# A sparse-row autoencoder on one core: from the second tile on, x loaded in three transfers a tile where it was two

## The chip, the cores and the metric

One NeuronCore of a Trainium2 chip runs the kernel. The metric is the device time in microseconds of one execution; three runs of the kernel before took 209.27 to 209.82 us, median 209.29.

## What is computed

```python
# x: 1024 x 10202 float32; w: 10202 x 32; b: 32
h = sigmoid(x @ w + b)       # 1024 x 32
y = sigmoid(h @ w.T)         # 1024 x 10202
```

x is read once (41.8 MB) and y written once (41.8 MB); w is 1.3 MB. Everything is float32.

## The kernel before

The 1024 rows are 8 **tiles** of 128 rows. The 10202 columns of a tile are 5 **chunks** of 2048 columns (the last one is moved back so that it ends at the last column; 2010 of its columns are new). A chunk is 4 **rounds** of four 128x128 blocks. x and y each have two tile buffers in SBUF, chosen by `parity`, the tile's number modulo 2.

What each engine does with a chunk:

- **TensorE (PE)**, line 318 on. `turn` (L326) waits for the chunk's part of x, transposes its 16 blocks against the identity into PSUM (L348), 4 to a bank, and counts `round_turned` up by one for each round. `add` (L351) multiplies the turned blocks with w into `sum_ps` (L355). `decode` (L366) makes 4 matmuls of h with w's columns (L374) into `logit_ps`. `chunk_step` (L378) strings them together: turn chunk c of tile t, add chunk c - 1, and decode chunk c - 1 of tile t - 1. So while tile t is read and summed, tile t - 1 is decoded. PE executes its instructions in the order in which they are written.
- **VectorE (DVE)** copies each turned round from PSUM to SBUF (L273).
- **ScalarE (ACT)** takes the sigmoid of the logits into `y_sb` (L217), and from its own queue issues the stores of y (L197).
- **SyncE (SP)** issues the loads of x (L143 for the first tile, L161 for the second, L139 for the others).

The transfers are cut by `MOVES = [0, 3]` (L40): chunks 0 to 2 in one transfer (128 rows of 6144 columns, 24 KB each, 3072 KB in all), chunks 3 and 4 in another (rows of 4058 columns, 16 KB each, 2029 KB). This holds for the stores of y of all tiles, and for the loads of x from the third tile (t = 2) on. The first tile is loaded in five transfers of a chunk each, with the three parts of w among them, and the second in three: chunk 0, chunks 1 and 2, chunks 3 and 4 (`SECOND`, L41).

What sets the order of the loads: SP issues those of the first two tiles at once. Then `tile_step` (L145) waits for each transfer of tile t until PE has turned all its chunks (`round_turned`), and issues the same transfer of tile t + 2 into the freed columns. PE waits for a transfer's semaphore where its first chunk is turned (`c in MOVES`, L334).

What sets the order of the stores: `store` (L192) is called behind the first sigmoid of the next chunk, and issues chunks 0 to 2 when chunk 3 is under way, chunks 3 and 4 when chunk 0 of the next tile is. Before it writes chunk 0 or chunk 3 of a buffer again, ACT waits for the store of two tiles earlier (L209).

The loads and the stores are on two queues, called q1 (SP's) and q10 (ACT's) in the profile; both are served by the core's 16 DMA engines. A transfer of 128 rows gives each of them 8 rows.

Of the kernel before, what the change touches and what calls it, by code (L numbers as in the profile page):

```python
# [5 lines left out]
def rec_autoencoder(nc: bass.Bass, x: bass.AP, w: bass.AP, b: bass.AP, y: bass.AP):  # L6
# [15 lines left out]
    ROWS, V = x.shape  # L22
# [6 lines left out]
    ROUNDS = BLOCKS // ROUND  # L29
    CHUNK_ROUNDS = 4  # L30
    CHUNK_BLOCKS = CHUNK_ROUNDS * ROUND
    CHUNK = CHUNK_BLOCKS * P
    CHUNKS = ROUNDS // CHUNK_ROUNDS
# [4 lines left out]
    EARLY = ROUNDS // 2  # L38
    WARM = 16
    MOVES = [0, 3]  # L40
    SECOND = [slice(0, 1), slice(1, 3), slice(3, 5)]  # L41
    W_FIRST = 2
    LATE = 1
    assert D == 32 and BLOCKS % (ROUND * CHUNK_ROUNDS) == 0 and TILES % 2 == 0 and TILES >= 4
# [2 lines left out]
    x_tiles = x.rearrange("(t p) v -> t p v", p=P)  # L47
    y_tiles = y.rearrange("(t p) v -> t p v", p=P)

    def chunk_cols(c):  # L50

        start = min(c * CHUNK, V - CHUNK)
        return slice(start, start + CHUNK)

    def move_cols(k):

        return slice(MOVES[k] * CHUNK, V if k + 1 == len(MOVES) else MOVES[k + 1] * CHUNK)

    def move_stop(k):

        return CHUNKS if k + 1 == len(MOVES) else MOVES[k + 1]

    ctx = ExitStack()
    with ctx:
        def sb(name, shape, dt=f32):
            return ctx.enter_context(nc.sbuf_tensor(name, shape, dt))
# [4 lines left out]
        def sem(name):  # L71
            return ctx.enter_context(nc.semaphore(name))

        x_sb = sb("x_sb", [P, 2, CHUNKS * CHUNK])
# [28 lines left out]
        pool_step = sem("pool_step")  # L103

        x_first = [sem(f"x_first{i}") for i in range(CHUNKS)]
        x_second = [sem(f"x_second{i}") for i in range(len(SECOND))]
        x_loaded = [sem(f"x_loaded{i}") for i in range(2 * len(MOVES))]
        round_turned = sem("round_turned")
        round_copied = sem("round_copied")
        round_copied_act = sem("round_copied_act")  # L110
# [14 lines left out]
        def early(t):  # L125

            return isinstance(t, int) and t == 0
# [7 lines left out]
        @block.sync  # L135
        def _(sp):
            def load(t, parity, k):
                cols = move_cols(k)
                sp.dma_start(x_sb[:, parity, cols], x_tiles[t, :, cols]).then_inc(x_loaded[parity * len(MOVES) + k], 16)  # L139

            def load_first(c):
                cols = slice(c * CHUNK, min(V, (c + 1) * CHUNK))
                sp.dma_start(x_sb[:, 0, cols], x_tiles[0, :, cols]).then_inc(x_first[c], 16)  # L143

            def tile_step(t, parity):  # L145
                for k in range(len(MOVES)):
                    sp.wait_ge(round_turned, ROUNDS * t + move_stop(k) * CHUNK_ROUNDS)
                    load(t + 2, parity, k)

            load_first(0)  # L150
            load_first(1)
            sp.dma_start(w_part[:, 0:W_FIRST, :], w_rows[:, 0:W_FIRST, :]).then_inc(w_loaded, 16)  # L152
            load_first(2)
            sp.dma_start(w_part[:, W_FIRST:, :], w_rows[:, W_FIRST:, :]).then_inc(w_more_loaded, 16)  # L154
            sp.dma_start(w_sb[:, CHUNKS - 1, :, :].rearrange("p m d -> p (m d)"), w_end_rows  # L155
                         ).then_inc(w_end_loaded, 16)
            load_first(3)
            load_first(4)
            for k, chunks in enumerate(SECOND):
                cols = slice(chunks.start * CHUNK, min(V, chunks.stop * CHUNK))  # L160
                sp.dma_start(x_sb[:, 1, cols], x_tiles[1, :, cols]).then_inc(x_second[k], 16)  # L161
            with sp.Fori(0, (TILES - 2) // 2) as i:
                for e in range(2):
                    tile_step(2 * i + e, e)
            for each in stored:
                sp.wait_ge(each, 16 * TILES // 2)
# [152 lines left out]
        def _(pe):  # L319
            def wait_copied(t, r):  # L320
                if early(t) and r % 2:
                    pe.wait_ge(round_copied_act, r // 2 + 1)
                else:
                    pe.wait_ge(round_copied, copies_done(t, r))

            def turn(t, parity, use, c, started):  # L326

                if early(t):
                    pe.wait_ge(x_first[c], 16)
                elif isinstance(t, int) and t == 1:  # L330
                    for k, chunks in enumerate(SECOND):
                        if c == chunks.start:
                            pe.wait_ge(x_second[k], 16)
                elif c in MOVES:  # L334
                    pe.wait_ge(x_loaded[parity * len(MOVES) + MOVES.index(c)], 16 * use)
                blocks = x_sb[:, parity, chunk_cols(c)].rearrange("r (p m) -> r m p", p=P)
                for r in range(c * CHUNK_ROUNDS, (c + 1) * CHUNK_ROUNDS):
                    bank = turn_ps[r % TURN_BANKS]

                    if r >= TURN_BANKS:  # L340
                        wait_copied(t, r - TURN_BANKS)
                    elif started and r < 2:
                        wait_copied(t - 1, ROUNDS + r - 2)
                    elif started:
                        wait_copied(t - 1, ROUNDS - TURN_BANKS)
                    for j in range(ROUND):
                        m = r % CHUNK_ROUNDS * ROUND + j
                        ins = nc.tensor.transpose(bank[:, j * P:(j + 1) * P], blocks[:, m, :], ident[:, :])  # L348
                    ins.then_inc(round_turned, 1)

            def add(t, parity, c):  # L351
                for r in range(c * CHUNK_ROUNDS, (c + 1) * CHUNK_ROUNDS):
                    wait_copied(t, r)
                    for j in range(ROUND):
                        ins = nc.tensor.matmul(sum_ps[j * D:(j + 1) * D, 0:P],  # L355
                                               w_sb[:, c, r % CHUNK_ROUNDS * ROUND + j, :],
                                               turned[:, (parity * ROUNDS + r) % TURNED, j * P:(j + 1) * P],
                                               start=(r == 0), stop=(r == ROUNDS - 1))
                    ins.then_inc(round_summed, 1)

            def add_quarters(t):
                pe.wait_ge(quarters_copied, t + 1)
                nc.tensor.matmul(sum_ps[:, P:2 * P], same_d[:, :], quarters[:, :],  # L363
                                 start=True, stop=True).then_inc(sum_ready, 1)

            def decode(t, parity, c, first, logits=logit_ps, behind=0):  # L366

                if c == 0:
                    pe.wait_ge(h_ready, t + 1)
                if not first:  # L370
                    pe.wait_ge(probs_ready, EVACS * (CHUNKS * t + c - behind))
                for g in range(G):
                    at = slice(g * D, (g + 1) * D)
                    ins = nc.tensor.matmul(logits[:, g * BANK:(g + 1) * BANK], h_sb[at, parity, :], w_cols[at, c, :],  # L374
                                           start=True, stop=True)
                ins.then_inc(logits_ready, 1)

            def chunk_step(t, parity, use, c, decodes_late):  # L378
                if c == 1:
                    add_quarters(t - 1)  # L380
                turn(t, parity, use, c, True)
                if c == 0:
                    add(t - 1, 1 - parity, CHUNKS - 1)
                    if decodes_late:
                        decode(t - 2, parity, CHUNKS - 1, False)
                elif c == 1:

                    pe.wait_ge(h_ready, t)
                    add(t, parity, 0)
                else:  # L390
                    add(t, parity, c - 1)
# [5 lines left out]
            for c in range(CHUNKS):  # L397
                turn(0, 0, None, c, False)
                if c == 1:
                    pe.wait_ge(w_loaded, 16)  # L400
                if c == W_FIRST + 1:
                    pe.wait_ge(w_more_loaded, 16)
                if c >= 1:
                    add(0, 0, c - 1)
            pe.wait_ge(w_end_trimmed, 2)
            pe.wait_ge(consts_ready, 1)
            for c in range(CHUNKS):
                chunk_step(1, 1, None, c, False)
                if c >= LATE:
                    pe.wait_ge(w_cols_ready, c - LATE + 1)  # L410
                    decode(0, 0, c - LATE, c == LATE)
            pe.wait_ge(w_cols_ready, CHUNKS)
            with pe.Fori(0, (TILES - 2) // 2) as i:
                for e in range(2):
                    t = 2 * i + 2 + e
                    for c in range(CHUNKS):
                        chunk_step(t, e, i + 1, c, True)
                        if c >= LATE:
                            decode(t - 1, 1 - e, c - LATE, False)
            last = (TILES - 1) % 2  # L420
# [31 lines left out]
```

## Time and profile before

| | |
|---|---|
| median of 3 runs | 209.29 us |
| the profiled execution, its own time | 209.14 us |
| span of the profile (first to last instruction) | 207.3 us |
| granted TensorE clock, mean of the span | 0.954 |
| PE busy | 178.2 us (86%) |
| VectorE busy | 101.2 us (49%) |
| ScalarE busy | 86.5 us (42%) |
| moved by DMA | 85.06 MB, 410 GB/s over the span |
| loads of x by line 139 | 12 (6 of 3072 KB, 6 of 2029 KB) |
| stores of y by line 197 | 16 (8 of 3072 KB, 8 of 2029 KB) |

All times in the rows are of the profiled execution and count from the span's start, which is why the last store lands at 206.9 and the time is 209.14. "Busy" of PE is modelled for pipelined matmuls. In a list of DMA issues, the last figure is the time from the issue of a transfer until its semaphore is complete, so it contains the time in which the transfer stood in its queue behind others.

### The profile page before, as it was taken

The page shows a single profiled execution, that of the slowest core. Times are in us where ns is not written, and L with a number is a line of the kernel's source. Part 1 is how long each engine was busy: PE and PEld are TensorE (multiplying, and loading weights), DVE is VectorE, ACT ScalarE, POOL GpSimd, SP SyncE. Part 2 cuts the span into 40 slices and gives each one's busy share as a digit, 9 for nine tenths or more (in the row PEclk, how much of TensorE's full clock was granted, in tenths as well). Part 3 has the DMA queues.
Part 4 walks back from the last instruction along what each step waited for, and adds up shares of the span by engine and source line. Part 5 has one row for each costly group of instructions (what it writes and reads, how often), then busy time and mean ns, then how long its engine had stood idle before and what let it go on. Part 6 is the DMA issues. An engine that isn't in the chain of part 4 may idle for free.

```text
span 207.3 us, 5479 instructions
## 1 busy us (share of the span) xinstructions
PE 178.2 (86%) x2272; PEld 130.2 (63%) x2272; DVE 101.2 (49%) x166; ACT 86.5 (42%) x100; POOL 2.1 (1%) x12
## 2 busy tenths in 40 slices
PE   7885989999999999999999999999999999662000
PEld 6865777766777677776677767777677776310000
DVE  0461966655566545665466654666446664000000
ACT  2331303333653345534454434544354533698000
POOL 4000000000000000000000000000000000000000
PEclk9996999999999999999999999999999999999555
DMA  6999999999999999999999999999999999999990
GB/s 223 425 409 434 423 425 447 411 439 404 435 418 435 428 425 420 427 411 442 431 423 436 417 428 436 425 432 431 422 433 423 439 441 406 424 405 451 412 385 25
DMA packets 5893, 85.06 MB, mean 410 GB/s; under 512 B 633, under 2 KB 633, under 8 KB 1401
## 3 DMA queue, kind: packets, MB, share of 16 engines
q1 hardware_dynamic: 3568, 43.10, 49.5%
q10 hardware_dynamic: 2312, 41.79, 47.3%
q8 instruction: 9, 0.15, 0.3%
q14 instruction: 4, 0.02, 0.0%
HBM read 43.10 MB, written 41.79 MB: 409 GB/s over the span
## 4 chain that ended last, share of the span: by engine, by line
PE 77%; DMA 7%; ACT 5%; SPq 1%; issue 1%; DVE 0%; ACTq 0%; DVEq 0%
PE work_ps L348 39%; PE logit_ps L374 18%; PE work_ps L355 18%; DMA x_sb<-in_r_x_dram 7%; ACT y_sb L217 5%; PE work_ps L363 2%; SPq L143 1%; SPq L155 0%; SPq L154 0%; SPq L152 0%; ACTq L197 0%; ACT h_sb L230 0%; DVE w_sb L307 0%; DVE quarters L279 0%; DVE w_sb L308 0%
## 5 line engine op out<-in xcount | busy, mean ns | idle before, releaser
L273 DVE COPY turned<-work_ps 128x512 f32<-128x512 f32 x150 | 93.8, 683 | 73.5 <-PE work_ps L348 73.3
L348 PEld LDWEIGHTS work_ps<-ident,x_sb 128*128 128x128 f32 x640 | 80.1, 196 | 30.0 <-issue 20.7
L217 ACT ACTIVATE y_sb<-logit_ps 128x1024 f32<-128x1024 f32 x74 | 71.8, 1025 | 63.4 <-PE logit_ps L374 61.2
L348 PE MATMUL work_ps<-ident,x_sb 128*128 128x128 f32 x640 | 90.5, 292 | 4.4 <-DMA x_sb<-in_r_x_dram 3.6
L374 PE MATMUL logit_ps<-w_cols,h_sb 32*128 32x512 f32 x296 | 42.2, 640 | 2.3 <-ACT y_sb L217 2.3
L355 PE MATMUL work_ps<-turned,w_sb 128*32 128x128 f32 x1280 | 43.2, 276 | 0.0
L355 PEld LDWEIGHTS work_ps<-turned,w_sb 128*32 128x32 f32 x1280 | 32.5, 109 | 5.5 <-issue 0.8
L374 PEld LDWEIGHTS logit_ps<-w_cols,h_sb 32*128 32x128 f32 x296 | 11.6, 183 | 11.0 <-issue 6.7
L230 ACT ACTIVATE h_sb<-work_ps,bias 128x128 f32<-128x128 f32 x8 | 2.9, 368 | 23.5 <-PE work_ps L363 23.5
L205 ACT COPY turned<-work_ps 128x512 f32<-128x512 f32 x10 | 5.9, 586 | 15.1 <-PE work_ps L348 15.1
L363 PEld LDWEIGHTS work_ps<-quarters,same_d 128*128 128x128 f32 x16 | 2.4, 188 | 6.0 <-DVE quarters L279 5.2
L217 ACT ACTIVATE y_sb<-work_ps 128x1024 f32<-128x1024 f32 x6 | 6.0, 1094 | 0.0
L374 PE MATMUL work_ps<-w_cols,h_sb 32*128 32x512 f32 x24 | 3.4, 638 | 1.9 <-ACT y_sb L217 1.4
L396 PE MATMUL work_ps<-ident 128*128 128x128 f32 x16 | 3.7, 424 | 1.5 <-POOL ident L178 1.5
L284 DVE STREAM_TRANSPOSE w_cols<-w_sb 128x512 f32<-128x512 f32 x5 | 4.9, 1029 | 0.0
L363 PE MATMUL work_ps<-quarters,same_d 128*128 128x128 f32 x16 | 3.9, 326 | 0.4 <-DVE quarters L279 0.4
L396 PEld LDWEIGHTS work_ps<-ident 128*128 128x128 f32 x16 | 3.3, 226 | 1.5 <-POOL ident L178 1.5
L279 DVE COPY quarters<-work_ps 128x128 f32<-128x128 f32 x8 | 2.3, 292 | 2.8 <-PE work_ps L355 2.1
L374 PEld LDWEIGHTS work_ps<-w_cols,h_sb 32*128 32x128 f32 x24 | 1.0, 183 | 3.7 <-ACT y_sb L217 3.0
L246 ACT ACT_TABLE_LOAD x1 | 1.3, 1283 | 2.7 <-issue 2.7
L184 POOL TENSOR_SCALAR_AFFINE_SELECT same_d<-same_d 128x128 f32<-128x128 f32 x4 | 1.2, 308 | 0.6
L307 DVE MEMSET w_sb<- 2x320 f32 x1 | 0.3, 325 | 0.1
(11 smaller groups left out, 1.8 us busy)
## 6 DMA issues: line engine op xcount, KB each, us to landing
out_dram<-y_sb ACTq DMA_DIRECT2D x8, 3072.0 KB, 21.4
x_sb<-in_r_x_dram SPq DMA_DIRECT2D x6, 3072.0 KB, 23.8
out_dram<-y_sb ACTq DMA_DIRECT2D x8, 2029.0 KB, 22.3
x_sb<-in_r_x_dram SPq DMA_DIRECT2D x7, 2029.0 KB, 25.5
x_sb<-in_r_x_dram SPq DMA_DIRECT2D x5, 1024.0 KB, 9.9
x_sb<-in_r_x_dram SPq DMA_DIRECT2D x1, 2048.0 KB, 22.2
w_sb<-in_L_rec_w_dram SPq DMA_DIRECT2D x2, 512.0 KB, 9.2
x_sb<-in_r_x_dram SPq DMA_DIRECT2D x1, 1005.0 KB, 15.8
```

What stands on the lines that cost most here:

```text
L143: sp.dma_start(x_sb[:, 0, cols], x_tiles[0, :, cols]).then_inc(x_first[c], 16)
L205: nc.scalar.copy(turned[:, r % TURNED, :], turn_ps[r % TURN_BANKS][:, :]).then_inc(round_copied_act, 1)
L217: nc.scalar.activation(cols[:, e * per:(e + 1) * per, :], logits[:, e * per * BANK:(e + 1) * per * BANK].rearrange("p (g v) -> p g v", v=B ...
L230: nc.scalar.activation(h_sb[:, parity, :], sum_ps[:, P:2 * P], ACT.Sigmoid, bias=bias[:, 0:1]).then_inc(h_ready, 1)
L273: nc.vector.tensor_copy(turned[:, slot, :], bank[:, :]).then_inc(round_copied, 1)
L279: nc.vector.tensor_copy(quarters[:, :], sum_ps[:, 0:P]).then_inc(quarters_copied, 1)
L284: nc.vector.transpose(w_cols[:, c, :].rearrange("k (i m) -> k m i", i=D), w_sb[:, c, :, :]).then_inc(w_cols_ready, 1)
L348: ins = nc.tensor.transpose(bank[:, j * P:(j + 1) * P], blocks[:, m, :], ident[:, :])
L355: ins = nc.tensor.matmul(sum_ps[j * D:(j + 1) * D, 0:P], w_sb[:, c, r % CHUNK_ROUNDS * ROUND + j, :], turned[:, (parity * ROUNDS + r) % TU ...
L363: nc.tensor.matmul(sum_ps[:, P:2 * P], same_d[:, :], quarters[:, :], start=True, stop=True).then_inc(sum_ready, 1)
L374: ins = nc.tensor.matmul(logits[:, g * BANK:(g + 1) * BANK], h_sb[at, parity, :], w_cols[at, c, :], start=True, stop=True)
L396: nc.tensor.transpose(turn_ps[0][:, 0:P], ident[:, :], ident[:, :])
```

## The change

From the third tile on, x is loaded in three transfers a tile, cut as the second tile's already were: chunk 0 (1024 KB), chunks 1 and 2 (2048 KB), chunks 3 and 4 (2029 KB). `X_MOVES = [0, 1, 3]` takes the place of `SECOND`, and the helpers `move_cols` and `move_stop` take the list as an argument. SP issues the load of chunk 0 when chunk 0 of the tile two before has been turned, and no longer when chunk 2 has; the loads of chunks 1 and 2 and of chunks 3 and 4 are issued at the same points as before. PE waits at chunks 0, 1 and 3. The second tile uses the same semaphores as the others, so the count that is waited for is one higher for the odd tiles. The stores of y keep `MOVES = [0, 3]`.

```diff
--- before.py
+++ after.py
@@ -38,7 +38,7 @@
     EARLY = ROUNDS // 2
     WARM = 16
     MOVES = [0, 3]
-    SECOND = [slice(0, 1), slice(1, 3), slice(3, 5)]
+    X_MOVES = [0, 1, 3]
     W_FIRST = 2
     LATE = 1
     assert D == 32 and BLOCKS % (ROUND * CHUNK_ROUNDS) == 0 and TILES % 2 == 0 and TILES >= 4
@@ -52,13 +52,13 @@
         start = min(c * CHUNK, V - CHUNK)
         return slice(start, start + CHUNK)
 
-    def move_cols(k):
-
-        return slice(MOVES[k] * CHUNK, V if k + 1 == len(MOVES) else MOVES[k + 1] * CHUNK)
-
-    def move_stop(k):
-
-        return CHUNKS if k + 1 == len(MOVES) else MOVES[k + 1]
+    def move_cols(k, moves=MOVES):
+
+        return slice(moves[k] * CHUNK, V if k + 1 == len(moves) else moves[k + 1] * CHUNK)
+
+    def move_stop(k, moves=MOVES):
+
+        return CHUNKS if k + 1 == len(moves) else moves[k + 1]
 
     ctx = ExitStack()
     with ctx:
@@ -103,8 +103,7 @@
         pool_step = sem("pool_step")
 
         x_first = [sem(f"x_first{i}") for i in range(CHUNKS)]
-        x_second = [sem(f"x_second{i}") for i in range(len(SECOND))]
-        x_loaded = [sem(f"x_loaded{i}") for i in range(2 * len(MOVES))]
+        x_loaded = [sem(f"x_loaded{i}") for i in range(2 * len(X_MOVES))]
         round_turned = sem("round_turned")
         round_copied = sem("round_copied")
         round_copied_act = sem("round_copied_act")
@@ -135,16 +134,17 @@
         @block.sync
         def _(sp):
             def load(t, parity, k):
-                cols = move_cols(k)
-                sp.dma_start(x_sb[:, parity, cols], x_tiles[t, :, cols]).then_inc(x_loaded[parity * len(MOVES) + k], 16)
+                cols = move_cols(k, X_MOVES)
+                sp.dma_start(x_sb[:, parity, cols], x_tiles[t, :, cols]
+                             ).then_inc(x_loaded[parity * len(X_MOVES) + k], 16)
 
             def load_first(c):
                 cols = slice(c * CHUNK, min(V, (c + 1) * CHUNK))
                 sp.dma_start(x_sb[:, 0, cols], x_tiles[0, :, cols]).then_inc(x_first[c], 16)
 
             def tile_step(t, parity):
-                for k in range(len(MOVES)):
-                    sp.wait_ge(round_turned, ROUNDS * t + move_stop(k) * CHUNK_ROUNDS)
+                for k in range(len(X_MOVES)):
+                    sp.wait_ge(round_turned, ROUNDS * t + move_stop(k, X_MOVES) * CHUNK_ROUNDS)
                     load(t + 2, parity, k)
 
             load_first(0)
@@ -156,9 +156,8 @@
                          ).then_inc(w_end_loaded, 16)
             load_first(3)
             load_first(4)
-            for k, chunks in enumerate(SECOND):
-                cols = slice(chunks.start * CHUNK, min(V, chunks.stop * CHUNK))
-                sp.dma_start(x_sb[:, 1, cols], x_tiles[1, :, cols]).then_inc(x_second[k], 16)
+            for k in range(len(X_MOVES)):
+                load(1, 1, k)
             with sp.Fori(0, (TILES - 2) // 2) as i:
                 for e in range(2):
                     tile_step(2 * i + e, e)
@@ -327,12 +326,8 @@
 
                 if early(t):
                     pe.wait_ge(x_first[c], 16)
-                elif isinstance(t, int) and t == 1:
-                    for k, chunks in enumerate(SECOND):
-                        if c == chunks.start:
-                            pe.wait_ge(x_second[k], 16)
-                elif c in MOVES:
-                    pe.wait_ge(x_loaded[parity * len(MOVES) + MOVES.index(c)], 16 * use)
+                elif c in X_MOVES:
+                    pe.wait_ge(x_loaded[parity * len(X_MOVES) + X_MOVES.index(c)], 16 * use)
                 blocks = x_sb[:, parity, chunk_cols(c)].rearrange("r (p m) -> r m p", p=P)
                 for r in range(c * CHUNK_ROUNDS, (c + 1) * CHUNK_ROUNDS):
                     bank = turn_ps[r % TURN_BANKS]
@@ -405,7 +400,7 @@
             pe.wait_ge(w_end_trimmed, 2)
             pe.wait_ge(consts_ready, 1)
             for c in range(CHUNKS):
-                chunk_step(1, 1, None, c, False)
+                chunk_step(1, 1, 1, c, False)
                 if c >= LATE:
                     pe.wait_ge(w_cols_ready, c - LATE + 1)
                     decode(0, 0, c - LATE, c == LATE)
@@ -414,7 +409,7 @@
                 for e in range(2):
                     t = 2 * i + 2 + e
                     for c in range(CHUNKS):
-                        chunk_step(t, e, i + 1, c, True)
+                        chunk_step(t, e, i + 1 + e, c, True)
                         if c >= LATE:
                             decode(t - 1, 1 - e, c - LATE, False)
             last = (TILES - 1) % 2
```

SP's queue, in its loop over two tiles: before, the two loads of the first of them (L139), each behind its wait for turned rounds.

```order
L139 ISA [waits round_turned]
L139 DMA x_sb<-in_r_x_dram 128x6144
L147 REGISTER_ALU
L139 ISA [waits round_turned]
L139 DMA x_sb<-in_r_x_dram 128x4058
```

With the change, three loads in the same place (L138 there).

```order
L138 ISA [waits round_turned]
L138 DMA x_sb<-in_r_x_dram 128x2048
L147 REGISTER_ALU
L138 ISA [waits round_turned]
L138 DMA x_sb<-in_r_x_dram 128x4096
L147 REGISTER_ALU
L138 ISA [waits round_turned]
L138 DMA x_sb<-in_r_x_dram 128x4058
```

The 6144-column load has become one of 2048 columns and one of 4096, each behind a wait of its own; the 4058-column load stands where it stood.

PE's queue at the start of chunk 1 in the loop (even tile): before, from the last decode of chunk 0's step to the first turns.

```order
L374 MATMUL logit_ps<-w_cols,h_sb 128x512 [waits probs_ready]
L374 MATMUL logit_ps<-w_cols,h_sb 128x512 x3
L363 MATMUL work_ps<-quarters,same_d 128x128 [waits quarters_copied]
L324 REGISTER_ALU
L348 MATMUL work_ps<-ident,x_sb 128x128 [waits round_copied]
L348 MATMUL work_ps<-ident,x_sb 128x128 x3
```

With the change.

```order
L369 MATMUL logit_ps<-w_cols,h_sb 128x512 [waits probs_ready]
L369 MATMUL logit_ps<-w_cols,h_sb 128x512 x3
L358 MATMUL work_ps<-quarters,same_d 128x128 [waits quarters_copied]
L323 REGISTER_ALU [waits x_loaded1]
L343 MATMUL work_ps<-ident,x_sb 128x128 [waits round_copied]
L343 MATMUL work_ps<-ident,x_sb 128x128 x3
```

The register instruction ahead of chunk 1's turns now waits for a load of x; no instruction of PE has moved.

## Rows read from the trace of the kernel before

**Rows 1.** The page: the span, the engines, all DMA packets.
```profile
span 207.3 us, 5479 instructions
...
PE 178.2 (86%) x2272; PEld 130.2 (63%) x2272; DVE 101.2 (49%) x166; ACT 86.5 (42%) x100; POOL 2.1 (1%) x12
...
DMA packets 5893, 85.06 MB, mean 410 GB/s; under 512 B 633, under 2 KB 633, under 8 KB 1401
```

**Rows 2.** Windows: length, five engines' busy us, granted PE clock, DMA share, GB/s.
```profile
100.00:120.00 20.00, 20.00 (x275) 14.53 (x274) 12.38 (x21) 9.01 (x11) 0.00 (x0) 1.00 1.01 429
200.00:202.00 2.00, 0.00 (x0) 0.00 (x0) 0.00 (x0) 0.00 (x0) 0.00 (x0) 0.50 0.83 353
202.00:204.00 2.00, 0.00 (x0) 0.00 (x0) 0.00 (x0) 0.00 (x0) 0.00 (x0) 0.50 0.12 49
```

**Rows 3.** DMA queues from 66 to 76 us, then all packets from 52 to 160.
```profile
q1 hardware_dynamic: 119, 2.47, 58.3%
q10 hardware_dynamic: 118, 1.79, 42.1%
...
DMA packets 2540, 46.27 MB, mean 428 GB/s; under 512 B 271, under 2 KB 271, under 8 KB 271
```

**Rows 4.** Line 143, the first tile's loads: who waited for it (us, times), landing.
```profile
  PE work_ps L348: 3.6, 3
...
DMA to landing us min/median/max: 4.9/9.9/15.8
```

**Rows 5.** Waits of SP's queue: us in total, times, longest us.
```profile
SPq L139 <- PE work_ps L348: 116.2, 12, 12.5
```

**Rows 6.** Timeline of SP's queue: three loads of x (start us, us).
```profile
36.72 0.33 SPq L139 DMA_DIRECT2D x_sb<-in_r_x_dram  x1
...
122.83 0.33 SPq L139 DMA_DIRECT2D x_sb<-in_r_x_dram  x1
...
131.28 0.33 SPq L139 DMA_DIRECT2D x_sb<-in_r_x_dram  x1
```

**Rows 7.** DMA issues: the loads of rows 6, size and us to landing.
```profile
x_sb<-in_r_x_dram SPq DMA_DIRECT2D x1, 3072.0 KB, 17.2
...
x_sb<-in_r_x_dram SPq DMA_DIRECT2D x1, 3072.0 KB, 27.8
...
x_sb<-in_r_x_dram SPq DMA_DIRECT2D x1, 2029.0 KB, 31.5
```

**Rows 8.** Timeline of PE: the turns of tile 7's chunks 0 and 3.
```profile
154.65 2.30 PE L348 MATMUL work_ps<-ident,x_sb 128*128 128x128 f32 x16
...
167.72 2.21 PE L348 MATMUL work_ps<-ident,x_sb 128*128 128x128 f32 x16
```

**Rows 9.** Timeline of ACT's queue: six stores, from tile 4's first on.
```profile
133.46 0.34 ACTq L197 DMA_DIRECT2D out_dram<-y_sb  x1
...
142.32 0.34 ACTq L197 DMA_DIRECT2D out_dram<-y_sb  x1
...
155.00 0.34 ACTq L197 DMA_DIRECT2D out_dram<-y_sb  x1
...
164.10 0.34 ACTq L197 DMA_DIRECT2D out_dram<-y_sb  x1
...
176.52 0.34 ACTq L197 DMA_DIRECT2D out_dram<-y_sb  x1
...
191.28 0.34 ACTq L197 DMA_DIRECT2D out_dram<-y_sb  x1
```

**Rows 10.** DMA issues: the first, fourth, fifth and sixth of rows 9, to landing.
```profile
out_dram<-y_sb ACTq DMA_DIRECT2D x1, 3072.0 KB, 30.3
...
out_dram<-y_sb ACTq DMA_DIRECT2D x1, 2029.0 KB, 18.1
...
out_dram<-y_sb ACTq DMA_DIRECT2D x1, 3072.0 KB, 13.2
...
out_dram<-y_sb ACTq DMA_DIRECT2D x1, 2029.0 KB, 15.6
```


## The prediction, made before the changed kernel ran

> **What bounds the kernel now.** I read the DMA rates first, because the page puts PE at 86% of the span and the transfers at nearly all of it [rows 1]. 85.06 MB pass in 207.3 us. In the window table the 16 engines are fully busy in the middle of the run (share 1.01, 429 GB/s) and nearly so until 202 us [rows 2]. The reader is to see two limits side by side there: TensorE is busy all 20 us of a middle window, and so are the DMA engines. Then I read how the two queues share the engines. SP's queue (q1) holds the loads of x, ACT's queue (q10) the stores of y. Between 66 and 76 us a load with rows of 24 KB runs against a store with rows of 16 KB: 119 packets moved 2.47 MB and 118 packets moved 1.79 MB [rows 3]. So the queues take turns **row by row**: one row of x, one row of y, whatever the size of each. An equal split of bytes would have given 2.13 MB to each. The share of the engines that a queue gets thus hangs on how many bytes its rows have. That is what the change touches: it cuts three-chunk rows into rows of one and of two chunks.
>
> The waits come third. PE's waits on x, 3.6 us in 3 waits, are all waits for line 143, the first tile's five separate loads [rows 4]; no later load is late. SP waits 116.2 us for turned rounds [rows 5], so six more issues, 0.33 us each [rows 6], cost its queue nothing.
>
> Last, the lead of the loads. Tile 3's three-chunk load is issued at 36.72 and lands 17.2 later, at 53.9; tile 7's is issued at 122.83 and lands 27.8 later, at 150.6 [rows 6, 7]. The issues go at PE's pace, (122.83 - 36.72)/4 = 21.5 us a tile, the landings at (150.6 - 53.9)/4 = 24.2 us a tile. The loads lose 2.7 us a tile. At tile 7 little is left: its first chunk is turned from 154.65 and the last transfer lands at 131.28 + 31.5 = 162.8, against 167.72 when chunk 3 is turned [rows 6 to 8]. The margin is **4.9 us**.
>
> **The change, part by part.** Services are at 428 GB/s [rows 3]: one chunk (1.05 MB) 2.45 us, two chunks of 2048 columns 4.90, the last two (2029 KB, 2.08 MB) 4.85, three chunks 7.35. A tile's loads and a tile's stores are 12.2 us each, before and after.
>
> 1. Tile 1's three loads keep sizes and order and only change semaphores: 0.
>
> 2. Tiles 2 to 7: the load of chunk 0 goes out two chunks of PE's work earlier, chunks 1 to 4 when they did. The queue of loads is never empty where this happens (in the middle both queues move rows without a gap), so an earlier issue moves no byte earlier: 0. Only chunk 0's semaphore comes earlier. Six more transfers are issued by SP, which has the time: 0. PE gets one more wait a tile, at chunk 1; what stands behind it are the turns of chunk 1, then every add and decode, and through these ACT's stores.
>
> 3. The turns of the queues. Each of the 16 engines serves 8 rows of a 128-row transfer. Before, a tile has 16 load rows and 16 store rows per engine, which keeps the two in step: load and store advance together, 24.2 us a tile, and both queues stay full. After, it has **24 load rows and 16 store rows**. While one tile of x is read, one and a half tiles of y could be written. But y is made at one tile in 21.5 us, so the stores catch up with ACT and are then served as they come; the loads get what is left, 21.5 - 12.2 = 9.3 us of service in each 21.5 where a tile needs 12.2, or a tile in 28.2 us. The lead goes faster than before.
>
> Where does the last load end? Before, it lands at 162.8, beside the first store of tile 4 at 133.46 + 30.3 = 163.8 [rows 9, 10]; the engines have then served all loads and four and a half tiles of stores. After, the service before that point also holds what the stores have gained. Tile 4's second store was issued at 142.32, twenty microseconds before; it will be through: +4.85. Tile 5's first store is issued at 155.00. As long as 8 load rows are left when it starts, its rows go in among them; the last load transfer alone has 8, so this holds for any start before about 162.8. All but its last row precede the last load row: 7/8 of 7.35, +6.4. So the last load lands at 162.8 + 4.85 + 6.4 = **174.1**, and PE, ready at 167.72, stands for **6.4 us** in sum over the last tile or two.
>
> The bounds: if tile 5's store gets nothing before the last load, it lands at 167.7 and PE stands for 0. If the two-chunk load before it is the late one (at 158.5, 162.8 - 158.5 + 4.85 = 9.2 us of loads are left, 4.3 of them, or 7 rows, in front of the last load; each goes with a 24 KB row of y, 0.61 + 0.92 us a pair, so 10.7, landing at 169.2 against its turn near 159.4, one 4.2 us chunk and a short wait after 154.65), PE stands for 9.8. I take 6.4, since PE's own delay also delays the store that does the harm.
>
> 4. What a delay of PE costs at the end. The stores at the end are still queued: tile 5's second lands at 164.10 + 18.1 = 182.2, and tile 6's first, issued at 176.52, at 189.7, so right behind it [rows 9, 10]. Alone it would need its service and the overhead of a lone transfer. The nearest row is the first load of the kernel, 1024 KB in 4.9 us, 2.5 over its service [rows 4]. So it could land at 176.52 + 7.35 + 2.5 = 186.4, and the slack is **3.4 us**; what follows (the last lands at 191.28 + 15.6 = 206.9) keeps its distance behind it, since those stores have more. A delay of 6.4 leaves 6.4 - 3.4 = **+3.0 us**: DMA engines that are full today stand idle near 180 us, because the loads were served too late and the stores too early. The bounds give 0 and +6.4.
>
> Sum: 209.14 (the profiled execution, span 207.3) + 3.0 = 212.1. The median of the runs is 209.29, 0.15 higher: 212.3.
>
> A rule that speaks against the change in another way: the chunk-0 transfer is 1024 KB, and rows show that such boundaries cost nothing here, as 428 GB/s hold across all loads and stores from 52 to 160 us [rows 3]. The Trainium skill, DMA: Bandwidth & Descriptors, Anatomy of one DMA — SWDGE (gpsimd) path, gives each DMA of that path a fixed cost of about 2.0 us beside its bytes. If it held for SP's queue too and were not hidden, six more would by that rule make an estimated 12 us; the trace disagrees where a queue is full.
>
> **The rivals.**
> - *No change.* The shift stays within the slack: PE is late by less than 3.4 us, or the stores don't get ahead, as when a queue that has run empty needs some rows' time to get back into the turns (that would hand the loads back several us a tile). For it: margins of 4.9 and 3.4 us must both be used up. Against: the count of packets in rows 3. Time 209.3.
> - *Faster.* The engines don't end together: from 200 to 202 us they still move 353 GB/s, from 202 to 204 only 49 [rows 2], yet the last store lands at 206.9, so a few lag. Shorter x rows could even out who lags. From the point where the lagging engines gain over 0.6 us it counts. If all lag went, the end would come near 202 + 0.5, 4.4 us sooner; half of that gives 207.1. Against: the rows of y, which are the only ones at the end, stay as they are.
> - *Slower by the boundaries.* Each added transfer costs what a lone one does over its service, 6 x 2.5 = 15 us: 224. Against: rows 3, as said. The rule of the skill named above is of this kind.
> - That the change doesn't do what it says: the order of SP's instructions shows three loads a tile; nothing is left to this.
>
> **How the numbers follow.** A measurement of this kernel tells about 0.3% (0.6 us) from no change. My forecast, loads starved by row turns and slower, 70%: 212.3, its own range 210 to 216. No change 22%. Faster 5%. Boundaries 3%. So slower 0.73, same 0.22, faster 0.05. The range takes in the no-change case below and the bound of +6.4 above: 209.0 to 216.0; left out are most of the faster case, the boundaries, and the edges of the main one, within 2 in 10.
>
> **What would show it.** Right: in a middle window q1 still has as many packets as q10 while both are full, but fewer bytes; stores land sooner after their issue than the 30.3 us of tile 4's first; the three-chunk pace of 24.2 us a tile becomes about 28 for the loads' landings; PE has waits on x in tiles 6 or 7, some 6 us; the last load lands near 174; the DMA share falls below 1 for some us around 180; the last store is issued near 197. The single claims fall separately: if q1's packets outnumber q10's, step 3 is wrong though loads may still be late; if PE is late and the end isn't, step 4's slack was too small a figure. Wrong as a whole: loads that land as before or sooner, no wait of PE on x after the first tile, or a DMA share of 1 up to 200 us with an earlier end.

## The result, and the profile after

The changed kernel takes 216.53 us (216.27 to 218.82, 4 runs) against 209.28 before: ratio 1.036, 95% interval 1.033 to 1.039, slower by 7.25 us. The forecast was 212.3 and slower; the sign held, the size is more than twice the forecast, and 216.53 lies above the range. The profiled execution took 216.50, its span 214.7. One of the four executions of run 2 below fell in a slower state and is left out of its time.

The page (span, engines, DMA packets, the shares of the chain that ended last), to set beside [rows 1]:

```profile
span 214.7 us, 5506 instructions
...
PE 181.0 (84%) x2272; PEld 131.3 (61%) x2272; DVE 101.9 (47%) x166; ACT 86.5 (40%) x100; POOL 2.1 (1%) x12
...
DMA packets 6756, 85.06 MB, mean 396 GB/s; under 512 B 728, under 2 KB 728, under 8 KB 1496
...
DMA 46%; PE 38%; ACT 5%; SPq 2%; issue 1%; DVE 1%; ACTq 0%; DVEq 0%
```

The same bytes go through in more and smaller packets, and the chain of waits now leads through loads of x for 46% of the span (7% before).

The two DMA queues (packets, MB, share of the engines), from 90 to 100 us, where mostly 24 KB rows of y run against mostly 8 KB rows of x, and below it PE's waits on x (us in total, times, longest):

```profile
q10 hardware_dynamic: 143, 2.95, 69.1%
q1 hardware_dynamic: 144, 1.31, 31.2%
```

```profile
PE work_ps L343 <- DMA x_sb<-in_r_x_dram: 11.6, 8, 4.0
```

Equal counts, as in [rows 3], and now 69% of the engines for the stores. PE waits 11.6 us on x where it waited 3.6 [rows 4].

SP's queue and the landings of its loads: tile 3's two-chunk load, tile 7's, and tile 7's last. They answer to [rows 6, 7]; the landings stand in the second fence in the same order.

```profile
34.69 0.33 SPq L138 DMA_DIRECT2D x_sb<-in_r_x_dram  x1
...
122.11 0.33 SPq L138 DMA_DIRECT2D x_sb<-in_r_x_dram  x1
...
135.59 0.33 SPq L138 DMA_DIRECT2D x_sb<-in_r_x_dram  x1
```

```profile
x_sb<-in_r_x_dram SPq DMA_DIRECT2D x1, 2048.0 KB, 21.8
...
x_sb<-in_r_x_dram SPq DMA_DIRECT2D x1, 2048.0 KB, 45.5
...
x_sb<-in_r_x_dram SPq DMA_DIRECT2D x1, 2029.0 KB, 41.6
```

The two-chunk loads land at 56.5 and 167.6, (167.6 - 56.5)/4 = 27.8 us a tile. The last load lands at 177.2.

The timeline of PE: the three long waits on x (in brackets), and what follows the last of them. Then the same two turns of tile 7, chunks 1 and 2, in the kernel before.

```profile
115.41 2.30 PE L343 MATMUL work_ps<-ident,x_sb 128*128 128x128 f32 x16 [1.02 <-DMA x_sb<-in_r_x_dram]
...
127.59 2.74 PE L343 MATMUL work_ps<-ident,x_sb 128*128 128x128 f32 x16 [3.57 <-DMA x_sb<-in_r_x_dram]
...
167.74 3.68 PE L343 MATMUL work_ps<-ident,x_sb 128*128 128x128 f32 x16 [3.98 <-DMA x_sb<-in_r_x_dram]
171.35 1.93 PE L350 MATMUL work_ps<-turned,w_sb 128*32 128x128 f32 x32
173.21 1.14 PE L369 MATMUL logit_ps<-w_cols,h_sb 32*128 32x512 f32 x8
174.28 2.21 PE L343 MATMUL work_ps<-ident,x_sb 128*128 128x128 f32 x16
...
178.51 2.22 PE L343 MATMUL work_ps<-ident,x_sb 128*128 128x128 f32 x16
```

```profile
159.28 2.20 PE L348 MATMUL work_ps<-ident,x_sb 128*128 128x128 f32 x16
...
163.49 2.21 PE L348 MATMUL work_ps<-ident,x_sb 128*128 128x128 f32 x16
```

Chunk 1 of tile 7 is turned 167.74 - 159.28 = 8.46 us later than before. Then it goes slowly: 6.54 us to the next turn where it took 4.21, another 2.33. The windows say why (the columns are those of [rows 2]: the last three figures are the granted clock, the DMA share and GB/s):

```profile
164.00:168.00 4.00, 0.26 (x1) 0.26 (x2) 0.00 (x0) 2.00 (x3) 0.00 (x0) 0.79 1.02 437
168.00:172.00 4.00, 4.00 (x30) 3.61 (x33) 2.62 (x4) 0.00 (x0) 0.00 (x0) 0.50 1.01 431
172.00:176.00 4.00, 4.00 (x47) 2.73 (x38) 1.11 (x3) 1.58 (x2) 0.00 (x0) 0.86 0.30 124
176.00:180.00 4.00, 4.00 (x56) 2.86 (x55) 2.26 (x5) 1.71 (x3) 0.00 (x0) 1.00 1.05 446
180.00:187.00 7.00, 7.00 (x106) 4.77 (x106) 4.23 (x7) 2.52 (x3) 0.00 (x0) 1.00 0.03 9
187.00:205.00 18.00, 8.31 (x86) 2.98 (x82) 0.29 (x1) 13.29 (x15) 0.00 (x0) 0.97 0.97 410
```

While PE waited, its granted clock fell to 0.50, the lower of its two levels (1.2 GHz), and stayed there while it turned the chunk. The loss itself shows in the DMA engines: from 172 to 176 us they are at a share of 0.30 and from 180 to 187 at 0.03, since the loads are in, or all but in, and no store is ready. In the kernel before they are full from 180 to 187:

```profile
180.00:187.00 7.00, 4.56 (x32) 1.28 (x32) 0.00 (x0) 7.00 (x9) 0.00 (x0) 1.00 1.00 428
```

These gaps make 4 x 0.70 + 7 x 0.97 = 9.6 us, more than the 7.4 by which the end moved. Part comes back at the end, where the 16 engines now finish closer together. The last 8 us of the span, before and with the change:

```profile
199.30:207.30 8.00, 0.00 (x0) 0.00 (x0) 0.00 (x0) 0.00 (x0) 0.00 (x0) 0.50 0.35 148
```

```profile
206.70:214.70 8.00, 0.00 (x0) 0.00 (x0) 0.00 (x0) 0.00 (x0) 0.00 (x0) 0.50 0.73 312
```

That is 5.2 us idle before and 2.2 now.

Three stores, tile 5's first, tile 6's first and the last, with their landings; they answer to [rows 9, 10].

```profile
159.31 0.34 ACTq L196 DMA_DIRECT2D out_dram<-y_sb  x1
...
187.31 0.34 ACTq L196 DMA_DIRECT2D out_dram<-y_sb  x1
...
202.07 0.34 ACTq L196 DMA_DIRECT2D out_dram<-y_sb  x1
```

```profile
out_dram<-y_sb ACTq DMA_DIRECT2D x1, 3072.0 KB, 16.1
...
out_dram<-y_sb ACTq DMA_DIRECT2D x1, 3072.0 KB, 9.9
...
out_dram<-y_sb ACTq DMA_DIRECT2D x1, 2029.0 KB, 12.2
```

Tile 6's first store is issued 10.8 us later than before (187.31 against 176.52), and lands 9.9 us after that at 197.2, 7.5 later than before; the last lands at 214.3, 7.4 later.

### The profile page after: what moved, and what is told of

It reads as the page before. It is cut to its first block, busy times and chain, and to the rows that moved or that the text cites. A ratio compares the mean times of both kernels' runs of the same rounds, so it can differ in the third digit from the quotient of the medians.

```text
span 214.7 us, 5506 instructions
## 1 busy us (share of the span) xinstructions
PE 181.0 (84%) x2272; PEld 131.3 (61%) x2272; DVE 101.9 (47%) x166; ACT 86.5 (40%) x100; POOL 2.1 (1%) x12
## 4 chain that ended last, share of the span: by engine, by line
DMA 46%; PE 38%; ACT 5%; SPq 2%; issue 1%; DVE 1%; ACTq 0%; DVEq 0%
DMA x_sb<-in_r_x_dram 46%; PE work_ps L343 20%; PE logit_ps L369 9%; PE work_ps L350 8%; ACT y_sb L216 5%; SPq L143 1%; PE work_ps L358 1%; DVE w_cols L283 0%; DVE turned L272 0%; SPq L155 0%; SPq L154 0%; SPq L152 0%; ACTq L196 0%; ACT h_sb L229 0%; DVE w_sb L306 0%
## 5 line engine op out<-in xcount | busy, mean ns | idle before, releaser
L343 PE MATMUL work_ps<-ident,x_sb 128*128 128x128 f32 x640 | 91.1, 293 | 12.4 <-DMA x_sb<-in_r_x_dram 11.6
L350 PE MATMUL work_ps<-turned,w_sb 128*32 128x128 f32 x1280 | 44.9, 283 | 0.0
L350 PEld LDWEIGHTS work_ps<-turned,w_sb 128*32 128x32 f32 x1280 | 33.6, 112 | 6.1 <-issue 1.1
L369 PEld LDWEIGHTS logit_ps<-w_cols,h_sb 32*128 32x128 f32 x296 | 11.6, 183 | 11.4 <-issue 7.1
```

The costliest lines, as they stand in the source:

```text
L350: ins = nc.tensor.matmul(sum_ps[j * D:(j + 1) * D, 0:P], w_sb[:, c, r % CHUNK_ROUNDS * ROUND + j, :], turned[:, (parity * ROUNDS + r) % TU ...
```

## The experiments

The theory to test is called that of turns: the queues take turns by row, and 24 load rows against 16 store rows starve the loads. Its rivals: the added transfers cost time of their own (fixed costs), and chunk 0's load harms because it is issued earlier (earlier issue). The ratios are to the kernel before, with 95% intervals.

**1. The stores cut in three as well.** In the change:

```diff
-    MOVES = [0, 3]
+    MOVES = [0, 1, 3]
     X_MOVES = [0, 1, 3]
```

> The change, with the stores of y cut in three as well (24 load rows and 24 store rows a tile and DMA engine, 22 transfers more in all than before). Turns theory: the queues are in step again, loads land at one tile in 24.2 us, PE has no wait on x after the first tile, time back to about 209.3 (208.5 to 210.5). Rival, fixed costs: each added transfer costs time of its own, so this is slower than the change's 216.5 by as much again for its 8 added stores (6 added loads cost 7.2, so 1.2 each: 226). Rival, earlier issue: chunk 0's load goes out early as in the change, so the time stays near 216.

210.38 us, 1.0057 (1.0040 to 1.0073). The change's 7.25 us are gone but for 1.1, with eight more transfers than the change has (14 more than the kernel before; the expectation's 22 is a miscount). From 66 to 76 us:

```profile
q1 hardware_dynamic: 227, 2.14, 50.6%
q10 hardware_dynamic: 226, 2.13, 50.4%
```

With rows of the same sizes on both sides, equal counts are equal bytes. The loads land at 24.9 us a tile, the last at 169.0. One part of the expectation missed: PE still waits for a load in tile 7, for 1.78 us, and turns that chunk in 3.25 us in place of 2.2. Fixed costs and earlier issue both fall: with 14 transfers more than the kernel before, the time is 1.1 us longer (1.5 at the interval's end), that wait and all, so some 0.1 us each at most.

**2. Chunk 0's load issued late.** In the change:

```diff
-                    sp.wait_ge(round_turned, ROUNDS * t + move_stop(k, X_MOVES) * CHUNK_ROUNDS)
+                    sp.wait_ge(round_turned, ROUNDS * t + max(move_stop(k, X_MOVES), 3) * CHUNK_ROUNDS)
```

> The change, but chunk 0's load is issued only when chunk 2 is turned, together with that of chunks 1 and 2, so at the point where the kernel before issued its three-chunk load. Turns theory: the cut makes the time, not the point of issue: 216.5 (215 to 218). Rival, earlier issue: back to 209.3. Rival, fixed costs: 216.5, as the number of transfers is the same.

215.27 us, 1.0281 (1.0251 to 1.0310). The cut alone, with before's points of issue, makes 5.9 of the 7.25 us. It is faster than the change (1.0334 to 1.0392) by 1.3 us. PE's long waits fall at the same chunks as in the change, 3.72 us in tile 5 and 4.07 in tile 7. Tile 6's first store goes out at 186.77, 0.5 us sooner than in the change, and takes 9.2 us to land where that took 9.9. So 0.5 us of the 1.3 come through PE, and the rest lies behind the issue of that store; what makes it was not settled.

**3. Two transfers, cut elsewhere.** In the kernel before, for x alone (the helpers take the list, as in the change; tile 1 as before):

```diff
+    X_MOVES = [0, 2]
```

> The kernel before, with x of the third tile and later cut into chunks 0 and 1, and chunks 2 to 4: two transfers of 16 and 24 KB rows, the first issued a chunk earlier than before's first, the second with chunk 4. Turns theory: 16 load rows against 16 store rows, in step, about 209.3 (208.8 to 210.5), loads landing at 24.2 us a tile. Rival, earlier issue: above 211. Fixed costs: 209.3, as the number of transfers is that of before.

209.64 us, 1.0020 (1.0009 to 1.0032). A load issued a chunk earlier, but 16 rows against 16: no change that counts, and the last load lands at 163.4.

**4. A row in two pieces.** In the kernel before:

```diff
+                to, of = x_sb[:, parity, cols], x_tiles[t, :, cols]
+                if k == 0:
+                    to = to.rearrange("p (n v) -> p n v", n=2)[:, :, 0:3056]
+                    of = of.rearrange("p (n v) -> p n v", n=2)[:, :, 0:3056]
+                sp.dma_start(to, of).then_inc(x_loaded[parity * len(MOVES) + k], 16)
```

> The kernel before, with its two loads a tile, their points of issue and their semaphores, but each row of the three-chunk load is two pieces of 3056 columns (12 KB each; 32 of the 6144 columns are left out, 16 behind each piece). Turns theory, if the turn is by contiguous piece: 24 load pieces against 16 store rows as in the change, PE waits on x in the last tiles, time 213 to 218. If the turn is by transfer or by partition row, and the pieces of a row go together: 209.3. Fixed costs and earlier issue: 209.3.

216.86 us, 1.0355 (1.0335 to 1.0374): the change's loss, without one more transfer, wait or semaphore, and at the old points of issue. The kernel leaves out 32 of the 6144 columns of each such row. The last load lands at 176.9, in the change at 177.2. From 92 to 100 us, where both queues are full (from 90 to 92 one store ended and the next had hardly begun):

```profile
q10 hardware_dynamic: 97, 2.33, 68.1%
q1 hardware_dynamic: 95, 1.08, 32.0%
```

So the turn goes by contiguous piece, neither by transfer nor by partition row. This is the run that decides.

**5. Four loads a tile.** In the change:

```diff
-    X_MOVES = [0, 1, 3]
+    X_MOVES = [0, 1, 2, 3]
```

> The change with x cut in four (chunks 0, 1, 2, and 3 with 4): 32 load rows a tile and engine against 16 store rows, six transfers more. Turns theory with its floor (the stores are already served as they come, so the loads can't lose more than the stores use): about the change's time, 215 to 219, the last load landing near 177. A theory without the floor, in which the loads' share goes by the count of rows: well above 220. Fixed costs: 216.5 + 7 = 224.

219.06 us, 1.0482 (1.0437 to 1.0526), just above the range that went with the floor and below the two other forecasts. Eight rows more cost 2.5 us where the first eight cost 7.25, so most of the floor is there; the last load lands at 179.9, 2.7 later than in the change. It is now this load that PE stands for, 6.78 us, and tile 6's first store goes out at 190.51, 3.2 later than in the change. Tile 5's second store, issued at 168.7, ran before the load's end too; that this makes it late was only argued.

**6. The other way round.** In the kernel before, for the stores of y alone (their helpers and semaphores take the list):

```diff
+    Y_MOVES = [0, 1, 3]
```

> The kernel before, with the stores of y cut in three (chunk 0, chunks 1 and 2, chunks 3 and 4) and x left in two: 16 load rows against 24 store rows. Turns theory: the loads get more than half of the bytes, the last load lands before the 162.8 us of before, the stores lag and ACT waits for some, the DMA engines stay full to the end; 209.3 (208.5 to 211). Fixed costs: 8 added transfers, 209.3 + 9 = 218.

210.18 us, 1.0052 (1.0035 to 1.0069). Now the stores are the ones that starve: the last load lands at 148.2, 14.6 us earlier than before, and ACT waits for stores (us in total, times, longest):

```profile
ACT y_sb L219 <- DMA out_dram<-y_sb: 17.1, 4, 5.9
```

This starvation costs about 1 us, the loads' costs 7. Stores that lag leave work for the DMA engines when the loads are in: they are full from 160 to 170 us, at 0.94 from 170 to 180 and at 0.78 from 180 to 190, so not full to the end as expected, but without a gap like the change's.

**7 and 8. PE kept busy while it waits.** First a control: the change with PE's loop written out.

```diff
-            with pe.Fori(0, (TILES - 2) // 2) as i:
-                for e in range(2):
-                    t = 2 * i + 2 + e
+            for t in range(2, TILES):
+                e = t % 2
...
```

> The change with PE's loop over the tiles written out (a control for the next run, the same instructions). All theories: 216.5 (215.5 to 217.5), and PE's granted clock at 0.5 for some microseconds after each long wait on x, in tiles 5 and 7.

218.55 us, 1.0444 (1.0410 to 1.0478), 2 us above the change, which was not expected. The stores and the loads are the same; the long waits fell at other places (2.29 us in tile 5, 1.82 in tile 6, 4.42 at tile 7's last load), and each was followed by a halved clock. Why they moved was not settled. Then, with that loop:

```diff
+    FILL = {(5, 3): 26, (7, 1): 32}
...
+                if (t, c) in FILL:
+                    r = c * CHUNK_ROUNDS
+                    wait_copied(t, r - TURN_BANKS)
+                    for _ in range(FILL[t, c]):
+                        nc.tensor.transpose(turn_ps[r % TURN_BANKS][:, 0:P], ident[:, :], ident[:, :])
```

> The control, with 26 transposes of the identity (3.5 us at full clock) ahead of PE's wait on x at chunk 3 of tile 5 and 32 of them (4.3 us) at chunk 1 of tile 7, where PE waited 3.57 and 3.98 us. They write PSUM that the chunk's own turns write over. If the halved clock comes from PE's idleness and costs what the trace of the change suggests (2.3 us behind the wait of tile 7; what it costs in tile 5 is taken up by the later wait), the clock stays at 1.0 there and the time is 2.3 us below the control, about 214.2. If the clock doesn't matter for the end, or isn't set by idleness: 216.5.

216.55 us, 1.0352 (1.0283 to 1.0420): the change's own time, and 2.0 us below the control, with intervals that meet at their ends. The difference in the profiled executions doesn't come through PE. The last store of the control, and the last of this run, with their landings in the same order:

```profile
203.70 0.34 ACTq L196 DMA_DIRECT2D out_dram<-y_sb  x1
```

```profile
203.69 0.34 ACTq L197 DMA_DIRECT2D out_dram<-y_sb  x1
```

```profile
out_dram<-y_sb ACTq DMA_DIRECT2D x1, 2029.0 KB, 13.0
```

```profile
out_dram<-y_sb ACTq DMA_DIRECT2D x1, 2029.0 KB, 10.6
```

They are issued at the same time, and this run's lands 2.4 us sooner. So these traces don't put the 2.0 us down to the clock. The same window of the control and of this run, the latter with one more:

```profile
178.00:182.00 4.00, 3.24 (x15) 3.24 (x16) 1.76 (x3) 0.00 (x0) 0.00 (x0) 0.59 0.20 85
```

```profile
178.00:182.00 4.00, 2.51 (x31) 2.33 (x35) 1.76 (x3) 0.80 (x1) 0.00 (x0) 1.00 0.47 199
168.00:172.00 4.00, 3.85 (x57) 3.08 (x56) 2.48 (x4) 0.00 (x0) 0.00 (x0) 1.00 1.01 431
```

Tile 7's two-chunk load lands at 168.1, half a microsecond later than in the change. There PE stood for it and had a clock of 0.50 from 168 to 172 us; here the 32 transposes filled the time, and the clock is 1.00. That speaks for idleness as the cause, but doesn't show it: here the clock also stayed at 1.00 behind waits of 1.85 us (tile 6, chunk 3) and 2.69 us (the last load) that nothing filled, while the control's wait of 1.82 us at tile 6, chunk 3, was followed by a turn of 3.55 us. What the clock gave back was taken up by the next wait: chunk 3 of tile 7 is turned from 179.49, as the last load lands, and tile 6's first store goes out at 188.28, in the change at 187.31. The time is the 216.5 forecast for a clock that doesn't matter at the end, though the control that it was to be set against had moved.

**9 and 10. PE late, loads untouched.** In the kernel before, with N = 26 and N = 78:

```diff
             last = (TILES - 1) % 2
+            wait_copied(TILES - 1, ROUNDS - TURN_BANKS)
+            for _ in range(N):
+                nc.tensor.transpose(turn_ps[2][:, 0:P], ident[:, :], ident[:, :])
             add(TILES - 1, last, CHUNKS - 1)
```

> The kernel before, with its loads and stores as they are, and 26 transposes of the identity (3.1 us) on PE behind the last turns of tile 7, ahead of its last add; they write PSUM that is free. All that follows, the stores from tile 6's second on, is issued about 3.1 us later. Slack theory (step 4 of the prediction): these stores stand in a full queue; alone they would land 182.12 + 4.85 + 2.5 = 189.5 against 194.7 (slack 5.2), 187.61 + 7.35 + 2.5 = 197.5 against 202.0 (4.6), 191.28 + 7.35 = 198.6 against 206.9 (8.3); a delay of 3.1 us costs nothing: 209.3. Rival: PE's end sets the kernel's end, so +3.1: 212.4.

209.41 us, 1.0002 (0.9993 to 1.0012): nothing, as the slack has it. The test is weaker than meant, as the store behind the transposes went out at 183.00, only 0.9 us after before's 182.12.

> The same with 78 transposes (9.2 us). Slack theory: 9.2 less the smallest slack, 4.6, is +4.6: 213.9 (213.2 to 214.6), with the DMA share below 1 between about 184 and 192 us. Rival, PE's end sets the end: +9.2, 218.5. Rival, PE never matters: 209.3.

211.07 us, 1.0108 (1.0062 to 1.0155), +1.7 and not +4.6; all three forecasts missed. Its last stores, tile 6's second and tile 7's two, with the landings of the first two:

```profile
188.44 0.35 ACTq L197 DMA_DIRECT2D out_dram<-y_sb  x1
...
193.94 0.35 ACTq L197 DMA_DIRECT2D out_dram<-y_sb  x1
...
197.60 0.34 ACTq L197 DMA_DIRECT2D out_dram<-y_sb  x1
```

```profile
out_dram<-y_sb ACTq DMA_DIRECT2D x1, 2029.0 KB, 6.9
...
out_dram<-y_sb ACTq DMA_DIRECT2D x1, 3072.0 KB, 10.1
```

The last is issued at 197.60, 6.3 us after before's 191.28 and not 9.2. The transposes took 8.7 us, 1.05 of it in place of a wait for ACT that PE has there before, and this execution was 1.2 us ahead of before's profiled one (tile 6's first store at 175.29, not 176.52); that leaves 6.4. 6.3 less the slack of 4.6 is 1.7. The slack was right; the lateness put into it was not.

## Why the forecast had the sign and not the size

**What bounds the kernel, and the turns by row (steps 1 to 3, first half): right.** The counts of the queues are equal where both are full, at every mix of sizes; the pace of the loads was forecast at 28.2 us a tile and is 27.8 in the mean, 24.1 to 29.7 tile by tile; and tile 4's first store lands 15.4 us after its issue where it took 30.3 [rows 10]. Runs 1, 3, 4 and 6 show that the ratio of pieces is what counts. The Trainium skill, DMA: Bandwidth & Descriptors, Queues, rings and completion order, says that an engine takes turns between its queues packet by packet; the trace agrees, as the two queues pass equal numbers of packets, each a contiguous piece of 8 to 24 KB; run 4 shows that it is the piece that counts. The page puts a packet at about 9 to 17 descriptors; here, in the packet records of the kernel before from 66 to 74 us, nearly every row of x is followed on its engine by one row of y (83 of each in all), and the measurement decides.

**The earlier issue at nothing (step 2): right within 1.3 us**, by run 2, of which 0.5 come through PE. SP's cost of nothing is right too: SP waits 116.4 us for turned rounds, as before.

**Where the last load ends: near.** Forecast 174.1, measured 177.2. All of tile 5's first store was through before it (landed at 159.31 + 16.1 = 175.4), as the forecast had it but for one row. The other 3 us are not settled; from 172 to 176 us the DMA engines stand at 0.30, so most had nothing left while this load still had rows to move.

**How long PE stands (step 3, the 6.4 us): wrong, and this is the step that failed.** PE was to stand for the last load; that load landed 1.3 us before its turn at 178.51, and PE stood for the one before it. PE's lateness at the store that matters is 10.8 us. It is made of two terms:

- 8.46 us from the two-chunk load of tile 7, which landed at 167.6. I had this case as the upper bound (169.2 and 9.8 us, worked out from a time of 158.5 that no row gives), and set it aside for the last load alone, with the argument that PE's own delay would delay the harmful store. The delay came (tile 5's first store went out at 159.31, not 155.00), and the load was late all the same. A wait is to be looked for at each transfer, not at the last.
- 2.33 us from the halved clock behind the wait. This term was missing altogether. That the slower matmuls make the 2.33 us is read from the timeline; run 8 doesn't settle what they cost the kernel. By an estimate it is less than 2.33: at full clock PE would have come to chunk 3 of tile 7 at 167.74 + (167.72 - 159.28) = 176.2 and stood there until the last load landed at 177.2, so 178.51 - 177.2 = 1.3 us are the clock's alone. The term could have been read from before's profile, in a turn behind a wait on the fourth load of tile 0 that took 3.44 us where others take 2.2, and in the window around it:

```profile
17.84 3.44 PE L348 MATMUL work_ps<-ident,x_sb 128*128 128x128 f32 x16 [2.56 <-DMA x_sb<-in_r_x_dram]
```

```profile
15.00:20.00 5.00, 2.44 (x22) 2.17 (x12) 0.69 (x1) 0.16 (x1) 0.00 (x0) 0.75 1.02 420
```

Tile 5's waits (1.02 and 3.57 us), which I had not forecast at all, don't add to the sum, since the later wait ends by the load and not by PE.

**What PE's lateness costs (step 4): right.** A lone store was put at 7.35 + 2.5 = 9.85 us, and tile 6's first took 9.9. That it fits to 0.1 is luck, as the same store takes 8.7 to 9.6 us in runs 2, 4, 5, 7 and 8. The slack was put at 3.4; 10.8 - 3.4 = 7.4, and the last landing moved by 7.4. Runs 9 and 10 agree once the lateness is read from the issues.

**The rivals.** No change needed less than 3.4 us of lateness; the boundaries of transfers cost some 0.1 us each at most (run 1), not 2.5, and the prediction's estimate of 12 us does not show in a full queue. The lag between engines at the end, on which the faster case was built, did shrink, by 3.0 us of idle time. It was not the shorter rows of x: run 10, with x untouched and a gap in the stores, has a share of 0.62 in its last 8 us, against before's 0.35. It gave back a part of the gap and no more. The range reached the upper bound of 9.8 us of lateness only, with no term for the clock.

## What to carry to other kernels

When loads and stores both have full queues, their shares of the DMA engines go by the bytes of a contiguous piece: cut both alike, or cut finer the one that can lag at no cost, which here are the stores. The price of a PE wait is the wait, plus what the halved clock behind it adds and no later wait takes up, less the slack of the work queued behind; look for the wait at every transfer, and work the slack out from issue and landing times. And a kernel whose DMA engines are full has two ends to watch: whatever makes the last loads late leaves those engines empty later.

## What was not expected of the hardware

- The turn is taken by contiguous piece within one transfer: two pieces of 12 KB in place of a row of 24 KB, in the same transfer, cost 7.5 us.
- PE's granted clock falls from 1.00 to 0.50 just behind a wait of 3.6 us and during one of 4.0 us, and the next 16 transposes take 2.74 and 3.68 us, not 2.21. With transposes that compute nothing in the wait's place it stays at 1.00 in run 8. A wait of 1.82 us was followed by a turn of 3.55 us in run 7, one of 1.85 us at the same chunk by a turn of 2.21 in run 8; why is open.
- Two profiled executions of nearly the same program differ by 2 us in their first 45 us: before's issued its first store at 47.15, its variants of runs 3, 4, 9 and 10 at 45.0 to 45.2. The time in the end is the same where the DMA engines are full (runs 3 and 9). What the fourth load of tile 0 did (it lands at 17.8 in before's, at 16.4 in the change's, with the clock halved in the former alone) seems to decide it (in run 8 it lands at 18.0, and the first store goes out at 47.55); why it varies is open.
